# Half of the last layer's routing and row stores placed in the second attention's program, with two shared tiles at the end

## What was changed

The normalisation, logits, choice of experts, ranks and row stores of batches 0 to 3 are instructions of the second attention's rounds. For batch f, normalisation and logits stand in round f + 2; the choice of experts of all four batches stands in round 6; the 32 row stores with the copies they read stand from the last step of round 6 through round 7. The spare tile `wide` holds these values, so the halves of the context are kept in the tile `twin` at other partitions and leave by four transfers for a batch instead of one. The last layer takes batches in the order 4 to 7, 0 to 3: it routes 4 to 7 alone, adding the kept counts of the first half to ranks and totals. Its plan of tiles (`plan`) stands at step 2 instead of 13. Six shared tiles stand before the routed ones, two behind them; the sum for a batch waits for its own shared tile instead of the last tile.

```diff
 attention_layer:
-    NS = 96
+    NS = 96 if causal else 112
+    READY, GN = B // 2, B // 2 * T
+    TOKENS, RANKING, GATING = {"zT": 24, "lg": 26}, {"cnt": 19, "rk": 23}, READY + 2
+    SCATTERS = GATING * STEPS + 31
...
     keep_context (ScalarE):
-                if c:
-                    act.wait_ge(c_low, c * 2)
+                if c >= 2:
+                    act.wait_ge(stored, (c - 1) * NS)
...
     GpSimd:
+            def scatter(n, k):
+                if n == k == 0:
+                    pool.wait_ge(slots_ready, 1)
+                    pool.wait_ge(padded, 16 * PADS)
+                pool.wait_ge(copied, n + 1)
+                pool.wait_ge(tagged, n + 1)
+                nc.gpsimd.indirect_dma_start(xs[:, :], bass.IndirectOffsetOnAxis(ap=slots[:, n, k:k + 1], axis=0),
+                                             staged[:, n % T, k, :], None).then_inc(scattered[n % T], 16)
...
+                    if routing:
+                        if 0 <= b - 2 < READY and h == 11:
+                            inverse_root_z(b - 2)
+                        q = b * STEPS + h - SCATTERS
+                        if 0 <= q < 2 * GN:
+                            scatter(q // 2, q % 2)
+            if routing:
+                for k in range(T):
+                    pool.wait_ge(scattered[k], 16 * 2 * GN // T)
...
     VectorE, in each step (the chains gate and place give up one operation a step):
+                        if 0 <= b - 2 < READY:
+                            if 8 <= h < 11:
+                                moments_z(b - 2, h - 8)
+                            if h == 13:
+                                offsets_z(b - 2)
+                        if b == GATING:
+                            next(gating, None)
+                            if h == RANKING["cnt"] + 1:
+                                keep_counts()
+                            if h > RANKING["rk"]:
+                                next(placing, None)
+                        q = b * STEPS + h - SCATTERS + 2
+                        if 0 <= q < 2 * GN and q % 2 == 0:
+                            tag(q // 2)
...
     ScalarE:
+            def stage(n):
+                if n == 0:
+                    act.wait_ge(nbz_ready, READY)
+                    act.wait_ge(tables_ready, 2)
+                if n >= T:
+                    act.wait_ge(scattered[n % T], 32 * (n // T))
+                f, t = n // T, n % T
+                for k in range(2):
+                    last = nc.scalar.activation(staged[:, t, k, 0:D], X[:, n, :], ACT.Identity, scale=rstd[:, f, t:t + 1], bias=nb[:, f, t:t + 1])
+                last.then_inc(copied, 1)
...
+                        if 0 <= b - 2 < READY:
+                            if h == TOKENS["zT"] - 2:
+                                normalise_z(b - 2)
+                            if h == TOKENS["zT"]:
+                                keep_z(b - 2)
+                            if h == TOKENS["lg"]:
+                                keep_logits(b - 2)
+                        if b == GATING and h == 2:
+                            exponent()
+                        q = b * STEPS + h - SCATTERS + 2
+                        if 0 <= q < 2 * GN and q % 2 == 0:
+                            stage(q // 2)
...
     TensorE:
+                        if 0 <= b - 2 < READY:
+                            if h == TOKENS["zT"]:
+                                turn_z(b - 2)
+                            if h == TOKENS["lg"]:
+                                logits(b - 2)
+                        if b == GATING:
+                            if h == RANKING["cnt"]:
+                                count()
+                            if h == RANKING["rk"]:
+                                rank()
...
 routed_layer:
-    FRONT = 8
+    FRONT = 6
+    batch = lambda q: (q + EARLY) % B
...
-                    sp.wait_ge(scattered, 16 * 2 * B * T)
+                    sp.wait_ge(scattered, 16 * 2 * GN)
...
+                nc.tensor.matmul(place, cbs[:], before[:], start=False, stop=False)
+                nc.tensor.matmul(place, first_cbs[:], same[:], start=False, stop=True)
+                nc.tensor.matmul(t_in[:, 0:NE], first_cbs[:], same[:, 0:NE], start=True, stop=False)
+                nc.tensor.matmul(t_in[:, 0:NE], cbs[:], same[:, 0:NE], start=False, stop=True).then_inc(rank_ps, 1)
...
-        RANKS, SHIFT, LATER, PER_STEP = 1, 7, 13, 2
+        RANKS, PLAN = 1, 2
...
     first_sum (GpSimd):
-                pool.wait_ge(yo_ready, N)
+                pool.wait_ge(yo_ready, b + 1 if b < FRONT else NT + b + 1)
...
-            for g in range(G):
-                scatter(g)
+            scatter()
...
-            for i in (N - 2, N - 1):
-                if is_routed(i):
-                    send(i)
...
     VectorE, in the steps:
-                if m == LATER:
-                    assert next(later, "none left") == "none left"
-                    place(1)
+                if m == PLAN:
                     plan()
```

More of the change, by code:

```diff
@@ L959, in __init__, with attention_layer @@
         self.rstd, self.nb, self.half = sb("rstd", [P, B, T]), sb("nb", [P, B, T]), sb("half", [P, T])
-def attention_layer(nc, X, Y, ident, w, consts, causal, held, room=None):
+def attention_layer(nc, X, Y, ident, w, consts, causal, held, room=None, routing=None):
     layer = "rope_" if causal else "ctx_"
@@ L1080, in attention_layer @@
                         (side if SIDE else ring).append((name, own, 0))
+                if routing:
+                    ring += [(name, b - 2, 0) for name, step in TOKENS.items() if step == h and 0 <= b - 2 < READY]
+                    ring += [(name, 0, 0) for name, step in RANKING.items() if step == h and b == GATING]
         spot = {use: (uses, n) for uses in (ring, side, lent) for n, use in enumerate(uses)}
-        assert len(spot) == len(ring) + len(side) + len(lent) == B * (GH * NG * T + len(AT))
+        assert len(spot) == len(ring) + len(side) + len(lent) == B * (GH * NG * T + len(AT)) + (READY * len(TOKENS) + len(RANKING) if routing else 0)
         def banks(name, b, k=0):
@@ L1306, in normalise @@
                     act.wait_ge(yT_ps, c)
+                if routing and c > READY:
+                    act.wait_ge(zT_ps, c - READY)
                 for t in range(T):
@@ L1459, in _ @@
             store_halves(1)
+            if routing:
+                for dst, src in route_loads:
+                    sp.dma_start(dst, src).then_inc(route_loaded, 16)
             for b in range(B):
@@ L1621, in offsets2, with cast_tables, moments_z @@
                 nc.vector.scalar_tensor_tensor(nb2[:], mv2[:, :, 0], -1.0, rstd2[:], ALU.mult, ALU.mult).then_inc(nb2_ready, 1)
+            def cast_tables():
+                dve.wait_ge(route_loaded, 16 * len(route_loads))
+                nc.vector.tensor_copy(upper, raw_tables[:, 0]).then_inc(tables_ready, 1)
+                nc.vector.tensor_copy(earlier, raw_tables[:, 1]).then_inc(tables_ready, 1)
+            def moments_z(f, k):
+                if k == 0:
+                    dve.wait_ge(done, f + 1)
+                    for t in range(T):
+                        last = nc.vector.bn_stats(stats[:, t, :], X[:, f * T + t, :])
+                    ch.do(last)
+                if k == 1:
+                    ch.sync()
+                    for t in range(T):
+                        last = nc.vector.bn_aggr(mv[:, f, t, :], stats[:, t, :])
+                    ch.do(last)
+                if k == 2:
+                    ch.sync()
+                    nc.vector.tensor_scalar_add(mv[:, f, :, 1], mv[:, f, :, 1], EPS).then_inc(varz_ready, 1)
@@ new lines, in offsets_z, with gate @@
+            def offsets_z(f):
+                dve.wait_ge(rstdz_ready, f + 1)
+                nc.vector.scalar_tensor_tensor(nb[:, f], mv[:, f, :, 0], -1.0, rstd[:, f], ALU.mult, ALU.mult).then_inc(nbz_ready, 1)
+            def gate():
+                dve.wait_ge(lg_kept, READY)
+                ch.do(nc.vector.tensor_reduce(best[:, :, 0], lg, AXX, ALU.max))
+                yield ch.sync()
+                nc.vector.tensor_tensor(lg, lg, each(best[:, :, 0], NE), ALU.subtract).then_inc(shifted, 1)
+                yield
+                yield
+                dve.wait_ge(e_ready, 1)
+                ch.do(nc.vector.tensor_reduce(best[:, :, 1], lg, AXX, ALU.add))
+                yield ch.sync()
+                ch.do(nc.vector.reciprocal(best[:, :, 0], best[:, :, 1]))
+                yield ch.sync()
+                ch.do(nc.vector.tensor_tensor(lg, lg, each(best[:, :, 0], NE), ALU.mult))
+                yield ch.sync()
+                for k, src in enumerate((lg, left)):
+                    one = hot[:, k]
+                    ch.do(nc.vector.tensor_reduce(best[:, :, 0], src, AXX, ALU.max))
+                    yield ch.sync()
+                    ch.do(nc.vector.tensor_tensor(one, src, each(best[:, :, 0], NE), ALU.is_equal))
```

(89 more changed lines are left out.)

223 lines of the change are left out of this document (135 added, 88 removed).

## What the kernel has to compute

```python
# third layer, 16 heads of 8
ctx = X @ We.T
influence = einsum('bqe,bke->bqk', ctx, ctx)
scores = einsum('bhqd,bhkd->bhqk', Q, K) * SCALE + 0.1 * influence[:, None]
out = (softmax(scores) @ V) @ Wo.T
# fourth layer, E = 8 experts, F = 512
probs = softmax(flat @ gate_W.T)
top_v, top_i = top_k(probs, 2)
gates = zeros((T, e)).at[arange(T)[:, None], top_i].set(top_v)
out_e = einsum('etf,efd->etd', silu(flat @ w1_e) * (flat @ w3_e), w2_e)
routed = einsum('te,etd->td', gates, out_e)
shared = mean over the 8 shared experts of the same form (w1_s, w3_s, w2_s)
out = 0.5 * shared + 0.5 * routed
```

## Baseline

| | |
|---|---|
| time, median of 3 runs | 1764.83 us (1761.75 to 1770.32) |
| the profiled execution: time, span | 1777.31 us, 1775.1 us |
| PE, DVE, ACT, POOL busy in the span | 84%, 69%, 58%, 46% |
| mean granted TensorE clock in the span | 0.898 |
| second attention | about 780 to 1382 us of the span |
| first product of the last layer | 1402.23 us |
| PE busy, 1492 to 1512 us (end of the shared tiles) | 10.19 of 20 us, clock 0.80 |
| last use of PE | before 1732 us |
| one step of the gate chain on DVE (128x128) | 0.29 us |
| moments of one batch on DVE | 0.87 + 0.38 + 0.17 us |

### Its profile

How to read it: one execution, slowest core, us unless ns; L and a number is a source line. 1 busy time by engine, 2 the same in 40 slices (tenths; PEclk the granted TensorE clock), 3 DMA queues, 4 the chain that set the end, 5 groups by cost and what they waited for, 6 DMA issues and landing times. The chain is left out here.

```text
span 1775.1 us, 26746 instructions
## 1 busy us (share of the span) xinstructions
PE 1488.4 (84%) x8751; PEld 871.4 (49%) x8757; DVE 1222.8 (69%) x3276; ACT 1022.0 (58%) x1749; POOL 814.0 (46%) x935
## 2 busy tenths in 40 slices
PE   3888888669999999587859999999998588999980
PEld 1445555334444444243334555555553466788870
DVE  1656767568788887267777888878883575676665
ACT  2454455435666665424635677777766554777862
POOL 1244534645666654424742202222100477588875
PEclk8888889769999999778958999999999599999995
DMA  7800000222222221000154354444440012444414
GB/s 215 289 1 1 1 1 1 63 61 70 73 74 73 74 74 34 6 12 1 52 124 119 87 135 124 123 118 101 126 94 2 28 65 62 139 143 143 137 52 142
DMA packets 97225, 143.77 MB, mean 81 GB/s; under 512 B 31778, under 2 KB 64547, under 8 KB 94512
## 3 DMA queue, kind: packets, MB, share of 16 engines
q1 hardware_dynamic: 92096, 133.59, 27.0%
q0 software_dynamic: 4992, 8.48, 1.4%
HBM read 103.93 MB, written 57.22 MB: 91 GB/s over the span
## 5 line engine op out<-in xcount | busy, mean ns | idle before, releaser
L1259 DVE TENSOR_REDUCE ctx_nm<-ctx_s 128x1 f32<-128x512 f32 x496 | 325.1, 681 | 75.4 <-PE ctx_s L1415 74.2
L1259 DVE TENSOR_REDUCE rope_nm<-rope_s 128x1 f32<-128x128 f32 x496 | 221.8, 479 | 67.8 <-PE rope_s L1418 66.3
L1659 ACT ACTIVATE rope_probs<-rope_st 128x1024 f32<-128x1024 f32 (+1 forms) x256 | 171.2, 702 | 137.9 <-PE rope_st L1762 136.5
L1659 ACT ACTIVATE ctx_probs<-ctx_st 128x1024 f32<-128x1024 f32 x192 | 189.8, 1022 | 69.5 <-PE ctx_st L1762 65.4
L1415 PE MATMUL ctx_s<-att_kst,att_qst 96*128 96x512 f32 x496 | 209.7, 453 | 12.3 <-PEq L120 7.7
L1415 PE MATMUL rope_s<-att_kst,att_qst 96*128 96x128 bf16 x496 | 148.2, 314 | 32.3 <-DMA att_kst<-rope_halves 18.6
L1762 PE MATMUL ctx_st<-att_qst,att_kst 98*128 98x512 f32 x512 | 164.2, 404 | 0.0
L1415 PEld LDWEIGHTS ctx_s<-att_kst,att_qst 96*128 96x128 f32 x496 | 96.0, 194 | 126.5 <-issue 55.4
L1524 POOL TENSOR_SCALAR_AFFINE_SELECT rope_probs<-rope_probs 128x256 f32<-128x256 f32 x256 | 98.1, 410 | 111.4 <-ACT rope_probs L1659 110.8
L1778 PE MATMUL ctx_out<-ctx_probs,att_vaug 128*32 128x512 f32 x768 | 136.0, 609 | 0.0
L2795 ACT ACTIVATE sw_silu<-sw_g 128x512 f32<-128x512 f32 x124 | 74.3, 599 | 82.2 <-PE sw_g L110 81.8
(11 more groups left out here) (443 smaller groups left out, 3557.4 us busy)
## 6 DMA issues: line engine op xcount, KB each, us to landing
sw_raw<-in_L_ffn_all SPq DMA_DIRECT2D x24, 768.0 KB, 4.5
sw_xs<-in_pad SPq DMA_DIRECT2D x65, 260.0 KB, 9.8
ctx_halves<-att_qk SPq DMA_DIRECT2D x24, 512.0 KB, 5.7
att_qst<-ctx_contexts SPq DMA_DIRECT2D x32, 384.0 KB
att_kst<-ctx_contexts SPq DMA_DIRECT2D x32, 384.0 KB
rope_halves<-att_qk SPq DMA_DIRECT2D x32, 256.0 KB, 3.3
att_qst<-rope_halves SPq DMA_DIRECT2D x32, 192.0 KB, 3.0
att_kst<-rope_halves SPq DMA_DIRECT2D x32, 192.0 KB, 3.3
```

Source lines behind the costliest of these rows:

```text
L1259: nc.vector.tensor_reduce(nm[:, g, j * T + t:j * T + t + 1], bank("s", b, n)[:, 0:keys], AXX, ALU.max, negate=True).then_inc(s_used, 1)
L1659: nc.scalar.activation(prob(n // GH % 2, n % GH)[:, u * units[0]:u * units[0] + units[u]], st_bank[u][:, 0:units[u]], ACT.Exp, scale=SCALE ...
```

## A guess before measuring

TensorE was taken to pace the second attention's overlapping key rounds and the routed tiles, GpSimd's row stores to hold the last layer around them. 1764.8 - 31 + 13 = 1747 us, range 1735 to 1761.

## Timing with the edit

The edit saved 0.8% of the run time.

The kernel after takes 1753.16 us (median of 6 executions, 1752.28 to 1756.77) against 1766.4 us for the kernel before beside it (median of 6): ratio 0.992, interval 0.9901 to 0.9938, so about 14 us (0.8%) less. A second comparison on another occasion gave 1748.93 against 1763.01 us, ratio 0.9916 (0.9883 to 0.9949), about 15 us less.

A forecast was written before the change was run, and what follows sets the result against it.

The forecast's parts named there:

- the gain in the last layer: Last layer: half the row stores leave and tiles are reordered, so the sums start near 1710 instead of 1741, minus 31 us.
- a cost in the attention: Second attention: work added to TensorE, ScalarE and VectorE, with late handovers, was to cost plus 13 us.
- the row stores ending at 1459: Last layer, GpSimd: with 32 row stores left, they end near 1416 + 43 = 1459 instead of 1502.51.
- routed tiles 34 us earlier: Last layer, TensorE: six shared tiles from 1402 end near 1478, instead of eight at 1512.
- the last product 17 us earlier: Last layer, TensorE: 23 routed and two shared tiles end near 1705 instead of 1722.
- the sums 31 us earlier: End of last layer: routed stores run under two shared tiles; 4.8 us after the last store, sums start near 1710, not 1741.
- A tile was put at 9.1 us: Last layer: TensorE's time for one tile, taken as 209/23, used to place the ends of the shared and routed tiles.
- TensorE's own added products: Second attention: TensorE gets about 5 us of added work, which counts in full.
- ScalarE's copies in the last round: Attention's last round, where ScalarE is the fuller engine: its copies cost about 4 us.
- late handovers: Second attention: late in-order handovers to TensorE cost perhaps 4 us.
- The other side: Attention: in-order queues expose all added engine time, 19 + 23 + 5 = 47 us, ending at 1781 us; slower given 0.06.

## Review

### Why the prediction was right

The forecast was 1747 us from 1764.8, that is 18 us less, with the gain in the last layer (31 us) set against a cost in the attention (13 us). Measured: about 14 us less (1753.16 against 1766.4, ratio 0.992, interval 0.9901 to 0.9938; a second time 0.9916). The mechanism was right on both sides; the timed size is about 4 us smaller than forecast.

**Main cause.** The time falls because the last layer is 32.7 us shorter (360.1 instead of 392.8 us in the traces), which is more than the longer attention costs, and it takes both halves of the change. One half moves the routing and the 32 row stores of four batches into the attention; the other puts two shared tiles behind the routed ones. Each was also run without the other. In microseconds after the layer's first product:

| routing and row stores of four batches | shared tiles in front | routed tiles start | last product ends | sums start | kernel time (median, against before) |
|---|---|---|---|---|---|
| in the last layer (before) | 8 | 108.4 | 323.4 | 338.7 | 1766.4 and 1763.4 us |
| in the last layer | 6 | 107.9 | 341.4 | 344.8 | 1771.29 us, 5 us slower |
| in the attention | 8 | 90.5 | 303.8 | 319.0 | 1760.16 us, 4 us faster |
| in the attention (after) | 6 | 71.1 | 302.6 | 306.5 | 1753.16 us, 14 us faster |

With all 64 stores in the layer the routed tiles start after 108 us whether eight or six tiles stand in front: TensorE waits for their rows, 8.07 us with eight and 25.64 us with six. With routing and stores of four batches gone there is no such wait, and the last product ends about 20 us earlier. Of these 20 us, 8.07 are the wait for the stores, and 9.3 lie in the eight shared tiles, which TensorE leaves 97.5 us after the first product before and 88.2 us after it with the move alone. That alone saves only 4 us, because the longer attention is paid as well and the sums still start 15.2 us behind the last product. Two shared tiles at the end give TensorE work while the last results are stored and loaded, and the sums then start 3.9 us behind the last product. Routing and stores moved together in every run; the wait is the stores', and what shortened the shared tiles is not separated (before, TensorE's granted clock was 0.87 from 1440 to 1480 us, and 1.00 in the same stretch of the layer with the move alone).

**The gain, term by term.** Forecast were the row stores ending at 1459 (one and the same layer start assumed), routed tiles 34 us earlier, the last product 17 us earlier, the sums 31 us earlier. Counted from the layer's first product, the traces give 37.2, 20.8 and 32.1 us for the last three, and the stores end 57.6 us after it, where 57 was forecast. Two readings were loose. The last product before was put at 1722 and ends at 1725.61, so the tail behind it is 15.3 us and not 19; as the sums themselves were read at 1741, this error falls out of the 31 us. A tile was put at 9.1 us and takes 9.35 before and 9.26 after, which makes 25 tiles 4 us longer than forecast; but the six shared tiles were done after 71 us and not after 76. That these two cancel, so that the last product came 302.6 us after the first with 303 forecast, is luck.

**The cost, term by term.** Forecast were 13 us: 5 for TensorE's own added products, 4 for ScalarE's copies in the last round, 4 for late handovers. From the first to the last residual of the attention the traces give 10.0 us. The four rounds that hold a batch's normalisation and logits are together 5.8 us longer, with TensorE full before and after (one of them takes 57.78 instead of 56.12 us); its added products in them have 6.2 us of busy time. So TensorE's term was about right. The round with the stores, where ScalarE went from 16.39 to 19.16 of 20 us busy, is only 1.7 us longer than before. The round with the choice of experts is 2.2 us longer; VectorE is busy 50.27 of its 53.59 us there, against 44.30 of 51.35 before, and that its added chain makes the round longer is argued from this and not tested. Not forecast at all was the step from the attention's last GpSimd operation to the last layer's first: 4.1 us instead of 1.0. So the sum of 13 came out as 10.0 + 3.1 partly by luck. Keeping the added semaphores from being cleared at that place left 3.92 us, and moving GpSimd's waits for its stores to an earlier, idle place left 4.09 us; the cause of the step is not settled. With the new attention in front of the old last layer the kernel took 1782.46 us against 1763.4: by the ratio a cost of 17 us, interval 12 to 22, so the forecast 13 lies in it.

**The other side.** The strongest way to a slower kernel, that the in-order queues expose all 47 us of added engine time, did not come. From the first to the last residual the traces show 20.6 us more busy time on ScalarE, 13.3 on VectorE and 8.2 on TensorE, and the stretch is 10.0 us longer. ScalarE, which got most of it, had room in those rounds (14.62 of 20 us busy before).

**What is left over.** From the attention's first residual to the end the two traces differ by 19.6 us, near the forecast of 18; the timed kernels differ by about 14. The traced difference does not hang on one pair: the old last layer took 392.8 and 393.0 us in two traces, the new one 360.1 to 361.2 us in four. Little of the gap is seen ahead of that residual: from the start of the second layer's last residual to it, it took 123.6 and 124.6 us in two traces with the old attention, 124.8 and 125.0 in two of the kernel after, and 125.5 to 127.3 in four others with the new attention. The interval of the first comparison (11 to 17.5 us) does not reach 19.6, that of the second (9 to 21 us) does. Where the other 5 us went is open.

### What to carry to other kernels

A serial stream of transfers on one engine that a later stage must wait for can be started in the stage before, where that engine stands idle; what it cost here was mostly what landed on the engine that set the pace (5.8 of 10.0 us lie in the four rounds where TensorE was full and got more products), not the sum of all that was added. Independent work kept for the end covers the stage's draining, but only if its absence at the front leaves no hole: here the order alone cost 5 us, the earlier stores alone saved 4, and both together saved 14. When estimating, count the joint between two programs as a term too: here it grew by 3.1 us.

### What the runs showed of the hardware

The stretches ahead of the change are not of one length: the first residual of the second attention came at 1040.46, 1035.59, 1027.32, 1028.96, 1036.82, 1036.84, 1033.46 and 1026.82 us in eight traces, of which all instructions ahead of the attention are the same. The granted TensorE clock of the stretch differs too; these are the windows of the first 650 us of the two traces with the lowest and the highest, that of before and the one with the order of tiles alone:

```profile
0.00:650.00 650.00, 529.82 (x4012) 291.07 (x4012) 441.27 (x1291) 332.74 (x590) 326.46 (x455) 0.89 0.24 72
```

```profile
0.00:650.00 650.00, 529.96 (x4104) 291.57 (x4105) 447.89 (x1318) 339.09 (x602) 332.68 (x468) 0.92 0.24 73
```

With 0.89 granted the first layer's last residual came at 360.70 us, with 0.92 at 353.03 us, and TensorE got through 4012 and 4104 products in the 650 us. The order is not strict: the earliest mark of all, 1026.82 us, has 0.91 in these 650 us. A gain of 1% read from one pair of whole spans can therefore be far from what it is (here 24.5 us of span against 14 us timed); a pair of marks close around the change, as 715.0 and 716.3 us in two traces of the same kernel, is the better measure.

The store of one row tile (128 rows) kept GpSimd busy for 0.96 us in most cases, with 0.30 us to the next one. That was so in the attention, with VectorE busy 18.54 of 20 us beside it, and in the last layer of before, with VectorE busy 55.91 of 86.10 us. The median time from issue to landing was 2.3 us in the attention, the last number of this line (DMA issues of the trace after):

```profile
sw_xs<-att_wide POOLq DMA_INDIRECT x32, 2.3
```

The Trainium skill ("DMA: Bandwidth & Descriptors", section "Anatomy of one DMA — SWDGE (gpsimd) path") gives about 2.0 us plus the bytes at 436 GB/s for one transfer, which for 128 rows of 520 bytes is 2.15 us, an estimate from that page; the trace agrees within 0.2 us.
